# Nine expert weight blocks cast to BF16 in DRAM, and 64-row remainders of both feature halves in one PSUM bank

### What does this kernel compute?

```python
x = layernorm(x + linear_attention(x) @ Wo.T)
h = x @ down_w + down_b
gate, topi = top2(softmax(x @ router_w + router_b - cost))
for k in range(2):
    for e, (w1, b1, w2, b2) in enumerate(experts):   # masked by topi[k] == e
        acc_k += gelu(gelu(h * mask) @ w1 + b1) @ w2 + b2
    out += acc_k * gate_k
out += 0.1 * shared_expert(h)
x = layernorm(x + out @ up_w + up_b + gelu(x) @ core_w + core_b)
```

### What does the change do?

Nine blocks, the second GEMM's of the groups 2, 4, ... 18, are copied during the stages ahead of the experts from DRAM to DRAM with conversion to BF16, in 36 pieces on GpSimd's queue; when such a block is loaded, its source is the BF16 copy. In the second GEMM the remainder of 64 rows is left out of the loop over the left half's tiles. At the start of the right half both halves' products of the remainder are computed by alternating matmuls, the left half's into partitions 0 to 63 of a bank and the right half's into 64 to 127; one VectorE instruction adds the bank to the accumulator, and two stores take the halves to their columns. The left half's slot is then released behind this pair.

```diff
+CASTS = [EX0 + 2 * g + 1 for g in (2, 4, 6, 8, 10, 12, 14, 16, 18)]
...
+    wb = nc.dram_tensor("wb", [len(CASTS), 4, 128, 2048], BF16, kind="Internal")
...
+    def cast(n):
+        nonlocal ncast
+        for _ in range(n):
+            i, q = divmod(ncast, 4)
+            t_cast[i] = po.dma(c_cast[i], two(wb.ap()[i, q]), wsrc(CASTS[i], q))
+            ncast += 1
...
     wo[0] = load("D", WO0, t_kvw)
     wo[1] = load("E", WO0 + 1, t_kvw)
+    cast(12)
...
     wo[2] = load("S", WO0 + 2, q_last[0])
+    cast(8)
     wo[3] = load("B0", WO0 + 3, t_at[0][15][0], t_kv[15])
+    cast(10)
...
     sw1 = load("E", SW1, wo_done[1][1])
+    cast(2)
...
     def load_half(key, hs, *free):
         po.after(*free)
-        toks = [po.dma(cin[hs[0]][2 * hs[1] + q],
-                       two(hslot(hs)[:, q * 2048:(q + 1) * 2048]),
-                       wsrc(key[0], 2 * key[1] + q)) for q in range(2)]
+        if key[0] in CASTS:
+            i = CASTS.index(key[0])
+            po.after(t_cast[i])
+            toks = [po.dma(cin[hs[0]][2 * hs[1] + q],
+                           hslot(hs)[:, q * 2048:(q + 1) * 2048],
+                           wb.ap()[i, 2 * key[1] + q]) for q in range(2)]
+        else:
...
     stream_into(("M", 0), *ys2[1])
+    cast(4)
     stream_into(("B1", 0), t_d0)
...
         for lh in range(2):
             key = (EX0 + 2 * gi + 1, lh)
             w, ck, _hs = have[key]
+            if lh and C[e] % 128:
+                r0 = C[e] - 64
...
+                pair = [have[(EX0 + 2 * gi + 1, k)] for k in range(2)]
+                pe.after(bfree[bi], *pair[0][1], *pair[1][1])
+                for hc in range(8):
+                    for k in range(2):
+                        f = mm(bank[bi][64 * k:64 * k + 64, :], Ub(hc, r0, 64),
+                               pair[k][0][:, hc * 512:hc * 512 + 512],
+                               hc == 0, hc == 7)
...
+                dst = Yacc[yb][:, 0:512]
+                if g == 0:
+                    t = dv.step(cp(dst, bank[bi][:]), tm, t_ydma[yb])
+                else:
+                    t = dv.step(tt(dst, dst, bank[bi][:], ALU.add), tm, t_y[(yb, 0)])
...
+                used((EX0 + 2 * gi + 1, 0), tm)
+                gelus(2)
             for r0, m in tiles(e):
+                if m < 128:
+                    continue
...
-            used(key, tm)
+            if lh or C[e] % 128 == 0:
+                used(key, tm)
```

More of the change, by code:

```diff
@@ L221, in build_nc @@
     c_out = cnt("c_out")
+    c_cast = [cnt(f"c_ca{i}") for i in range(len(CASTS))]
     pe, ac, dv, po, sp = Lane(cPE), Lane(cAC), Lane(cDV), Lane(cPO), Lane(None)
@@ L239, in load @@
                        wsrc(blk, q)) for q in range(4)]
+    t_cast = [None] * len(CASTS)
+    ncast = 0
+    def cast(n):
[4 more added lines that the diff above has]
+            ncast += 1
     bfree = [None] * 8
@@ L924, in load_half @@
         po.after(*free)
-        toks = [po.dma(cin[hs[0]][2 * hs[1] + q],
-                       two(hslot(hs)[:, q * 2048:(q + 1) * 2048]),
-                       wsrc(key[0], 2 * key[1] + q)) for q in range(2)]
+        if key[0] in CASTS:
[5 more added lines that the diff above has]
+        else:
+            toks = [po.dma(cin[hs[0]][2 * hs[1] + q],
+                           two(hslot(hs)[:, q * 2048:(q + 1) * 2048]),
+                           wsrc(key[0], 2 * key[1] + q)) for q in range(2)]
         have[key] = (hslot(hs), toks, hs)
@@ L1176, in gemm2 @@
             w, ck, _hs = have[key]
+            if lh and C[e] % 128:
+                r0 = C[e] - 64
+                bi = 3 + nm % 3
+                nm += 1
+                yb = ytile[(e, r0)]
+                pair = [have[(EX0 + 2 * gi + 1, k)] for k in range(2)]
[5 more added lines that the diff above has]
+                               hc == 0, hc == 7)
+                        pe.after(t_U[hc])
+                        if hc == 7 and k == 1:
+                            tm = pe.step(f)
+                        else:
+                            pe.do(f)
+                dst = Yacc[yb][:, 0:512]
+                if g == 0:
+                    t = dv.step(cp(dst, bank[bi][:]), tm, t_ydma[yb])
+                else:
+                    t = dv.step(tt(dst, dst, bank[bi][:], ALU.add), tm, t_y[(yb, 0)])
+                bfree[bi] = t
+                t_y[(yb, 0)] = t_y[(yb, 1)] = t
+                used((EX0 + 2 * gi + 1, 0), tm)
+                gelus(2)
             for r0, m in tiles(e):
+                if m < 128:
+                    continue
                 bi = 3 + nm % 3
@@ L1204, in y_store @@
             yb = ytile[(e, r0)]
+            if m < 128:
+                for k in range(2):
+                    t_ydma[yb] = sp.dma(c_ys[yb],
+                                        yd.ap()[BASE[e] + r0:BASE[e] + r0 + 64,
+                                                k * 512:(k + 1) * 512],
+                                        Yacc[yb][64 * k:64 * k + 64, 0:512],
+                                        t_y[(yb, 1)])
+                continue
             t_ydma[yb] = sp.dma(c_ys[yb], yd.ap()[BASE[e] + r0:BASE[e] + r0 + m, :],
@@ L1263, in build_nc @@
     t_yall = list(t_ydma)
-    assert nco == 32 and npos == len(stream) and len(spare) == 4
+    assert nco == 32 and npos == len(stream) and len(spare) >= 4
+    assert ncast == 4 * len(CASTS)
     fPE, fAC, fDV = cnt("fPE"), cnt("fAC"), cnt("fDV")
```

### What does the profiler show before the change?

How to read it: one execution, slowest core, us unless ns; L and a number is a source line. 1 busy time by engine, 2 the same in 40 slices (tenths; PEclk the granted TensorE clock), 3 DMA queues, 4 the chain that set the end, 5 groups by cost and what they waited for, 6 DMA issues and landing times.

```text
span 1206.6 us, 18248 instructions; the slowest of 8 cores (1189.6 to 1206.6 us)
## 1 busy us (share of the span) xinstructions
PE 1060.3 (88%) x7106; PEld 589.8 (49%) x7106; DVE 433.5 (36%) x731; ACT 280.9 (23%) x487; POOL 215.8 (18%) x292
## 2 busy tenths in 40 slices
PE   5899999998999899798899698976988878877996
PEld 2344443343444334365688554433556766653442
DVE  0343434446679683026312112210211111112467
ACT  0110132442223254246211020111111111111225
POOL 7000100000011101522122121111222121224100
PEclk9999999999999899899999898987989899998898
DMA  9999990407259935899999999999999999999936
GB/s 147 164 176 163 167 227 1 70 1 145 65 108 187 150 47 95 189 171 167 182 163 160 193 166 199 183 188 197 167 186 166 162 177 167 161 167 254 210 83 206
DMA packets 94096, 186.32 MB, mean 154 GB/s; under 512 B 7025, under 2 KB 11889, under 8 KB 94002
## 3 DMA queue, kind: packets, MB, share of 16 engines
q0 software_dynamic: 73216, 146.82, 77.3%
q1 hardware_dynamic: 20786, 38.25, 10.1%
HBM read 291.73 MB, written 27.53 MB: 265 GB/s over the span
## 4 chain that ended last, share of the span: by engine, by line
PE 58%; DMA 27%; DVE 8%; issue 4%; ACT 2%; POOL 1%; another core or an unknown queue 1%; DVEq 0%; ACTq 0%; POOLq 0%
PE bk L245 56%; DMA rC<-wts 11%; DMA rD<-wts 8%; DMA rS<-wts 5%; DVE ms L260 3%; DMA rA<-x 3%; DVE rA L260 2%; PE bk L249 2%; DVE ms L271 1%; ACT rC L257 1%; DVE rA L274 0%; ACT rB L257 0%; ACT ms L257 0%; POOL rD L90 0%
## 5 line engine op out<-in xcount | busy, mean ns | idle before, releaser
L257 ACT ACTIVATE rC<-bk,sml 128x192 bf16<-128x192 f32 (+3 forms) x160 | 76.8, 481 | 432.6 <-PE bk L245 427.3
L245 PE MATMUL bk<-rC 128*128 128x512 bf16 (+5 forms) x928 | 158.8, 330 | 21.2 <-DMA rC<-wts 19.3
L245 PE MATMUL bk<-rD,rB 128*128 128x128 bf16 x2048 | 125.1, 225 | 27.3 <-DMA rD<-wts 26.4
L245 PEld LDWEIGHTS bk<-rD,rB 128*128 128x128 bf16 x2048 | 121.8, 101 | 33.1 <-issue 32.0
L245 PEld LDWEIGHTS bk<-rC 128*128 128x128 bf16 (+1 forms) x928 | 88.3, 100 | 86.5 <-issue 38.9
L260 DVE TENSOR_TENSOR rA<-rA,bk 128x512 f32<-128x512 f32 x64 | 43.8, 684 | 181.0 <-PE bk L245 181.0
L245 PE MATMUL bk<-rE,rC 128*128 128x512 bf16 (+1 forms) x424 | 95.7, 379 | 9.7 <-DMA rE<-wts 6.3
L90 POOL DMA_DIRECT2D rC<-wts x72 | 52.1, 759 | 234.4 <-PE bk L245 213.6
L245 PE MATMUL bk<-rC,rE 128*128 128x192 bf16 (+3 forms) x608 | 82.3, 294 | 1.2 <-DMA rE<-wts 1.2
L90 POOL DMA_DIRECT2D rE<-wts x76 | 54.9, 738 | 151.9 <-PE bk L245 132.6
L245 PE MATMUL bk<-rD,rA 128*128 128x512 bf16 x256 | 62.7, 397 | 18.7 <-DMA rA<-x 18.7
(11 more groups left out here) (127 smaller groups left out, 1250.6 us busy)
## 6 DMA issues: line engine op xcount, KB each, us to landing
rE<-wts POOLq DMA_DIRECT2D x76, 512.0 KB, 25.1
rC<-wts POOLq DMA_DIRECT2D x72, 512.0 KB, 27.5
rS<-wts POOLq DMA_DIRECT2D x38, 512.0 KB, 42.0
rD<-wts POOLq DMA_DIRECT2D x32, 512.0 KB, 21.3
rA<-x POOLq DMA_DIRECT2D x16, 512.0 KB, 48.7
yd<-ms SPq DMA_DIRECT2D x16, 512.0 KB, 9.8
out<-rA SPq DMA_DIRECT2D x32, 256.0 KB, 2.8
rB<-wts POOLq DMA_DIRECT2D x12, 512.0 KB, 14.9
```

Source lines behind the costliest of these rows:

```text
L245: return lambda e: e.matmul(o, lt, r, start=a, stop=z, skip_group_check=skip)
L257: return lambda e: e.activation(o, i, f, **kw)
```

### What were the times without the change?

| | |
|---|---|
| median of 3 runs | 1211.81 us (1207.58 to 1213.1) |
| the profiled execution | 1208.15 us, span 1206.6 us |
| TensorE busy | 1060.3 us, 88% of the span |
| chain that ended last | PE 58%, DMA 27%, DVE 8%, issue 4% |
| of it, landings of weights | rC 11%, rD 8%, rS 5% |
| TensorE waiting for weights, 470 to 1150 us | rD 26.4 us, rC 19.3 us, rS 15.3 us, rE 7.6 us |
| HBM | 291.73 MB read, 27.53 MB written |

### What was expected?

From 600 to 1090 us weight loads on a full DMA array set the pace, with TensorE close behind. 1212 - 60 (BF16 loads) + 5 (casts showing) gives 1157, and 2 us from the clock gives 1155 us, between 1132 and 1186.

### Did it help?

The kernel now needs 3.9% less time.

The changed kernel takes 1164.18 us (median of 10 runs, 1159.54 to 1168.07) against 1211.87 us: a ratio of 0.9605, 95% interval 0.9582 to 0.9628, or 48 us less. Timed again, on the chip of the last three experiments, the same pair of kernels gave 0.957 (0.9548 to 0.9592). The profiled execution took 1171.3 us, longer than any of the 10; its slowest core, core 3, spans 1169.4 us, and the cores lie between 1148.2 and 1169.4 us. In some executions one die ran at a lower clock: medians count them, ratios and intervals leave them out.

The account below looks back on a forecast made before the run.

Parts of the forecast that it names:

- A BF16 load takes half the time of a converting one: Expert stage: a 2.1 MB block falls from about 13.4 to 6.7 us, so nine blocks give 60 us.
- The paired remainders in a shared bank add little of their own: Second GEMM: pairing saves some 27 us of TensorE, keeping it under the lowered DMA limit, with little gain of its own.
- the later release of the left half's slot: Second GEMM: the slot is freed a few us later, which the deeply queued loads were said to absorb.
- The casts hide in the idle time: Before 480 us: 32 of 36 casts are issued against 153 us of idle DMA; most of their 107 us should hide.
- The rival: Ahead of the experts: casts take 240 us against 153 idle, delaying projection weights 87 us, to near 1240 us; slower given 0.07.
- What the casts cost at the end: Next to the first expert loads: the last six casts take 20 us, of which 5 us was taken to show.
- Two microseconds from a better clock: Whole kernel: fewer gaps at a better clock may give 2 us more.

Follow-up runs that it names:

- the last three experiments: Beside the kernel before (1201.03 us) on one chip: both parts 1149.43 us, casts without paired remainders 1156.60, both parts with one block cast 1146.33.

### Why was the prediction right, and what it mis-sized?

The forecast was 1155 us, from 1132 to 1186, and the kernel took 1164.18 us against 1211.87 us before. The main cause of the gain is the one it named: the expert stage waited for a DMA array that was full, and nine of its forty expert blocks are now read as BF16 instead of FP32, from copies (casts) made earlier, while the array stood half idle. With the casts and the BF16 loads alone, and the matmuls as before, the time fell by 3.64% on a chip where both parts together gave 4.30%: five sixths of the gain.

- A BF16 load takes half the time of a converting one: predicted from the two queues' rates as 1.7 us against 3.3 us for 0.52 MB. Measured by taking all BF16 loads away: about 1.8 and 3.6 us. Nine blocks save 64 us of the array where 60 were forecast, and with one block cast and loaded nine times the kernel took 1153.39 us, 57 us less than the 1210.85 us of the kernel that has the paired remainders and no casts. The term was right.
- A load's time thus fits the bytes read, not those written: 1.05 MB in 3.58 us and 0.52 MB in 1.8 us are both about 293 GB/s. No run separates the bytes read from the conversion itself. The Trainium skill, page "DMA: Bandwidth & Descriptors", section "Specifications", puts the limit of HBM at about 358 GB/s for a core. Those 293 GB/s and the other queue's traffic beside them (11.55 MB in 400 us, 29 GB/s) stay under it, and no run here shows which part of the path sets the rate.
- The paired remainders in a shared bank add little of their own, because TensorE is the second limit: right, and in a stronger form than was written. Alone they made no difference (a ratio of 1.0025, 0.999 to 1.0059): TensorE's waits for weights grew from 69 to 87 us. Behind the casts they gave 0.66%, about 8 us, where without them TensorE was busy 370 us of 400. The pairs do run side by side, two matmuls in 0.215 us. What the later release of the left half's slot costs, which was set at nothing, no run isolates.
- The casts hide in the idle time: mostly right, but mis-sized. The step that failed is the price of a cast, taken as that of a load, 3.3 us, so that 32 casts would fill 107 us of 153 idle ones. Up to 480 us the array's share rose from 0.70 to 1.03 for 16.55 MB more, that is 5.0 us for each 0.524 MB, with what other transfers were slowed counted in. A cast reads 1.05 MB and writes 0.52 MB in DRAM, half as many bytes again as a load reads. The array was full until 480 us, and other transfers beside the casts came late: a reload of x, which the output projection adds to its product, made VectorE wait 4 to 5 us, a wait that the kernels with no cast or one block cast do not have, and the scatter of the tokens began 4 us later; behind the last casts, which landed near 476 us, a load took 34.7 us where such loads had taken 12.7 us. The rival, in which a cast costs two loads and holds up the output and down projections by 87 us to 1240 us, came about only to that extent: TensorE waited for none of their weights.
- What the casts cost at the end was set at 5 us, for the last ones beside the first expert loads. Casting one block in place of nine made the kernel 3 us faster on one chip, with intervals that overlap, and 8 us across two comparisons, and the loads of the gathered tokens began 4 and 8 us earlier. The size was near, in part by luck: it was worked out from the low price, and the wait for x was not in it.
- Two microseconds from a better clock: the granted clock from 600 to 1050 us rose from 0.94 to 0.95, and no run isolates what that brought.

The forecast's 57 us became 48 us in the first comparison and 52 us in the second. With only one block cast, which takes most of the casts' price away, the two comparisons gave 56 and 54 us, where the forecast without that price is 62 us. So 6 to 8 us are missing from what the BF16 loads, the pairs and the clock bring together. Why 64 us saved on the array make no more than that no run isolates; TensorE, busy 358 us of 400 with both parts, is a candidate.

### What carries over to other kernels?

Where one stage waits for a full DMA array and an earlier one leaves it idle, data that is converted on the way in can be converted ahead of time, DRAM to DRAM, and read back at half the bytes: count the idle time by the array's share in each window, and price the copy by what it reads and writes, not by a load (here 5.0 us against 3.58 us). Look also at what the copies slow on the way: here loads that had landed in 2.9 us took 11.1 us, and the stage ahead ended 4 us later. When a second engine stands close behind the first limit, saving work on it can be worth nothing alone (here 1.0025) and something once the first limit gives way (here 0.66%), so the two parts have to be measured both apart and together.

### What did the runs show of the hardware?

Two 64-column matmuls run side by side as a pair, and a pair behind a wait for weights ran at half the speed. The windows of core 0 after the change (length, busy us and instructions of TensorE, its weight loads, VectorE, ScalarE and GpSimd, granted clock, DMA share, GB/s): a wait, the pairs right behind it, and pairs behind unbroken work:

```profile
684.70:688.60 3.90, 0.00 (x0) 0.00 (x0) 0.69 (x1) 0.00 (x0) 0.00 (x0) 0.92 1.06 170
688.70:691.10 2.40, 2.40 (x12) 1.18 (x14) 0.00 (x0) 0.00 (x0) 0.00 (x0) 0.50 1.09 179
714.00:715.40 1.40, 1.40 (x16) 0.63 (x12) 0.64 (x1) 0.00 (x0) 0.00 (x0) 1.00 1.10 224
```

Starts of matmuls in the second of these windows, from the timeline of the same core (start us, us, operation):

```profile
689.04 0.63 PE L259 MATMUL bk<-rS,rC 128*64 128x512 bf16 x1
689.07 0.63 PE L259 MATMUL bk<-rC 128*64 128x512 bf16 x1
689.47 0.63 PE L259 MATMUL bk<-rS,rC 128*64 128x512 bf16 x1
689.50 0.63 PE L259 MATMUL bk<-rC 128*64 128x512 bf16 x1
```

Behind the wait the granted clock is 0.50, the lower of its two levels (1.2 GHz), and pairs start 0.43 us apart; behind unbroken work it is 1.00 (2.4 GHz) and they start 0.215 us apart. So this wait cost more than its own 4 us: the six pairs of the second window took about 1.3 us longer than at the higher clock (an estimate, from 0.43 and 0.215 us).

Of the DMA array, with all eight cores at work, a converting copy of 0.524 MB from DRAM to DRAM took 5.0 us (with what it slowed counted in), a converting load of as much 3.58 us, and a load from a BF16 source 1.8 us.
